# Reordering the per-head attention phase and spreading GpSimd's weight splits over it

## Chip, cores and metric

The kernel runs on the 8 cores of one Trainium2 chip. Each core takes 4 of the 32 sequences (128 tokens by 128 features each); weights are replicated, and the cores exchange nothing. The metric is the device time of the slowest core, in microseconds. The engines are TensorE (PE, its weight loads PEld), VectorE (DVE), ScalarE (ACT), GpSimd (POOL) and SyncE (SP, which issues every DMA here).

## What is computed

The reference is two layers on x of shape (32, 128, 128), each an attention block and a feed-forward block with residuals; every block reads a layer norm of x:

```python
x = x + L0_xattn(layernorm(x), ctx)   # one head, the 32 largest scores of a row, softmax
x = x + L0_ffn(layernorm(x))          # per-feature relu networks
x = x + L1_xattn(layernorm(x), ctx)   # 16 heads of 64, softmax(q k / 8) v, output projection, tanh gate
x = x + L1_ffn(layernorm(x))          # 8 experts 128 -> 512 -> 128, gelu, two chosen by a softmax gate
```

Two parts matter here. The third block is the per-head phase: for each of 4 sequences and 16 heads a 128x128 score tile, its softmax, the product with the values, and then one projection of all 1024 head features of a sequence. In the fourth every expert runs on every token, and its output is weighted by the gate. The experts' weights are scaled and written as a pair of float16 tensors (a high part and the remainder), and each product is made of three float16 matmuls.

## The kernel before, in words

Each engine has its own program, written out by hand; the engines are joined by semaphores. An engine never passes an instruction that waits, so the order in each program decides what is late.

**Per-head phase.** A unit n (0 to 7, `UNITS`) is half of the heads of a sequence: sequence j = n // 2, half g = n % 2. It has two groups u = 2n and 2n+1 of four heads each, 16 in all. A group passes through: TensorE `scores` (both groups of a unit at once, L477), VectorE `maxima(u)` (L1023), ScalarE `exps(u)` (L794, four exponentials with their sums), VectorE `reciprocal(u)` (L1030), GpSimd's normalisation (L323), TensorE `turn_p(u)` (transposes, L499), VectorE `copy_p(u)` (L1037), then TensorE `values(n)` (L508) for both groups, and `copy_o(n)` by ScalarE (L804) or, for unit 5, by VectorE (L1135). TensorE's loop over n does scores(n+1), at n = 3 and 5 `project` of a whole sequence (8 chunks, L524), turn_p(2n), values(n-1), turn_p(2n+1). VectorE's loop (L1114 to L1133) does, for n = 1 to 5: reciprocal(2n+1), maxima(2n+2), then maxima(2n+3) and `update_c` (adds the projection to x, L1053) for n = 3 and 5, copy_p(2n), for even n only now maxima(2n+3), reciprocal(2n+2), copy_p(2n+1). At n = 5 it starts `norm_d(0)` (L1061), the statistics and Newton steps of the next layer norm for sequences 0 and 1; `go_on` puts some of these tiny steps between the others, and the last step, `apply`, writes xn. After the loop, L1141 onwards, come the last groups.

**Experts.** 16 steps s: pair p = s // 8 of sequences, expert s % 8. A step is layer1 (12 matmuls, TensorE), gelu (4 on ScalarE, L849), the high part (ScalarE, L863), the remainder `split_h` (VectorE, L1170), layer2 (24 matmuls, L584 to L586) and `combine` (VectorE, L1186). Between them VectorE runs the gates and `norm_d(1)` for the second pair, whose xn TensorE transposes in `turn_d(1)` after layer1(6).

**GpSimd.** Its program is: splits of experts 0 to 3 (six instructions each in `split_expert`, L279: four TENSOR_SCALAR and two TENSOR_TENSOR) among the early phases, then 16 normalisations with one bias addition ahead of the fifth, then the splits of experts 4 to 7, 24 instructions. `layer1` waits until its expert's split has ended (`e_split`).

Of the kernel before, what the change touches and what calls it, by code (L numbers as in the profile page):

```python
# [21 lines left out]
ALU = mybir.AluOpType  # L22
# [6 lines left out]
J = B // CORES  # L29
# [7 lines left out]
CH = HEADS * DH // P  # L37
DVE_H = 6
PE_H = INNER - DVE_H
UNITS = 2 * J  # L40
E, HID = 8, 512
# [19 lines left out]
R_BO, R_BOUT, R_BC, R_WOUT, R_WIN, NR = range(6)  # L61
# [17 lines left out]
def build(nc, t, out):  # L79
    with ExitStack() as ctx:  # L80
        def sb(name, shape, dt=F32):
            return ctx.enter_context(nc.sbuf_tensor(name, shape, dt))
# [4 lines left out]
        def blk(a, j, n=1):  # L87
            return a[:, P * j:P * (j + n)]
# [5 lines left out]
        rows = sb("rows_sb", [P, NR * P])  # L94
# [47 lines left out]
        tgate = sb("tgate", [P, 1])  # L142
        boC = sb("boC", [P, P])
# [37 lines left out]
        def bank(b):  # L181
            return ps[:, b, :]

        def pair(a, p):
            return a[:, HALF * p:HALF * (p + 1)]
# [30 lines left out]
        c_s, c_max, c_exp, c_rec, c_norm, c_t, c_tc, c_pv, c_o, c_out, bias_c, x_c = map(sem, (  # L216
            "c_s", "c_max", "c_exp", "c_rec", "c_norm", "c_t", "c_tc", "c_pv", "c_o", "c_out", "bias_c", "x_c"))
# [10 lines left out]
        E_A, E_B, E_C = 1, 3, 4  # L228
# [38 lines left out]
        @block.gpsimd  # L267
        def _(pool):
            own = Own(pool, pool_own)
            pool.memset(eps[:, 0:1], LN_EPS)  # L270
            pool.memset(eps[:, 1:2], LN_EPS * LN_EPS).then_inc(eps_ok, 1)
            pool.wait_ge(ld_wa, 16)
            pool.wait_ge(ld_cols, 16)
            pool.tensor_tensor(diag[:, :, :], ident.unsqueeze(1).to_broadcast([P, PE_H, P]),
                               cols[:, C_W2:C_W2 + PE_H].unsqueeze(2).to_broadcast([P, PE_H, P]),
                               ALU.mult).then_inc(b_diag, 1)


            def split_expert(e):  # L279
                w1, w2 = w1raw[:, e, :], w2raw[:, e, :]  # L280
                pool.wait_ge(ld_e[e], 32)
                one = own.did(pool.tensor_scalar(w1, w1, float(W1SCALE), 0.0, ALU.mult, ALU.add))  # L282
                two = own.did(pool.tensor_scalar(w2, w2, float(W2SCALE), 0.0, ALU.mult, ALU.add))
                own.after(one)
                three = own.did(pool.tensor_scalar(w1hi[:, e, :], w1, 1.0, 0.0, ALU.mult, ALU.add))
                own.after(two)
                four = own.did(pool.tensor_scalar(w2hi[:, e, :], w2, 1.0, 0.0, ALU.mult, ALU.add))
                own.after(three)
                pool.tensor_tensor(w1lo[:, e, :], w1, w1hi[:, e, :], ALU.subtract)  # L289
                own.after(four)  # L290
                pool.tensor_tensor(w2lo[:, e, :], w2, w2hi[:, e, :], ALU.subtract).then_inc(e_split, 1)  # L291

            def add_bias(bias, normed, mark):

                pool.wait_ge(xn_ok, normed)
                xv = x[:, :].rearrange("p (j d) -> p j d", j=J)
                pool.tensor_tensor(xv, xv, bias.unsqueeze(1).to_broadcast([P, J, P]), ALU.add).then_inc(mark, 1)

            pool.wait_ge(ld_rows, 16)
            pool.wait_ge(a_wvo, 1)  # L300
            own.did(pool.tensor_tensor(boA[:, :], blk(wvo, 1), blk(rows, R_BO), ALU.add))
            own.after()
            add_bias(boA[:, :], J, bias_a)
            for e in range(E_A):
                split_expert(e)

            add_bias(blk(rows, R_BOUT), 2 * J, bias_b)
            for e in range(E_A, E_B):
                split_expert(e)
            pool.wait_ge(tg_ok, 1)  # L310
            own.did(pool.tensor_scalar(boC[:, :], blk(rows, R_BC), tgate[:, 0:1], 0.0, ALU.mult, ALU.add))

            pool.wait_ge(xn_ok, 3 * J)
            for e in range(E_B, E_C):
                split_expert(e)
            for u in range(2 * UNITS):
                if u == 4:
                    own.after()
                    add_bias(boC[:, :], 3 * J, bias_c)

                pool.wait_ge(c_rec, u + 1)
                pv = pr[:, u % 4, :].rearrange("p (a n) -> p a n", n=P)
                pool.tensor_tensor(pv, pv, prec[:, u % 4, :].unsqueeze(2).to_broadcast([P, 4, P]),  # L323
                                   ALU.mult).then_inc(c_norm, 1)
            for e in range(E_C, E):
                split_expert(e)


        @block.tensor
        def _(pe):  # L330
# [59 lines left out]
            for j in range(J):  # L390
                ins = pe.matmul(blk(bank(VA), j), blk(ctxT, j), wvo[:, 0:P], start=True, stop=True)
# [34 lines left out]
            for p in range(2):  # L426
                pe.wait_ge(xT_ok, 3 + p)
                for b in (SB_DVE, SB):
                    ins = pe.matmul(ps[M * p:M * (p + 1), b, 0:HALF], win, pair(x32, p), start=True, stop=True)
# [11 lines left out]
            for p in range(2):  # L441
                for i in range(JP):
                    ins = pe.matmul(blk(bank(OB[p]), i), blk(gB[M * p:M * (p + 1), :], i),
                                    rows[M * p:M * (p + 1), R_WOUT * P:(R_WOUT + 1) * P], start=True, stop=True)
# [54 lines left out]
            def turn_p(u):  # L499

                pe.wait_ge(c_norm, u + 1)
                if u >= 2:
                    pe.wait_ge(c_tc, u - 1)
                for a in range(4):
                    ins = pe.transpose(blk(bank(PT[u % 2]), a), blk(pr[:, u % 4, :], a), ident)  # L505
                ins.then_inc(c_t, 1)
# [14 lines left out]
                                        blk(pts[:, (2 * n + e) % 4, :], a), start=True, stop=True)  # L521
                ins.then_inc(c_pv, 1)

            def project(j):  # L524
                pe.wait_ge(c_o, 2 * j + 2)
                if j == 0:
                    pe.wait_ge(ld_wo, 16)
                if j >= 1:

                    pe.wait_ge(x_c, j)  # L530
                if j == J - 1:

                    pe.wait_ge(d_lgs, 1)
                for c in range(CH):
                    ins = pe.matmul(blk(bank(OUT), j % JP), oT[:, j % 2, c, :], wo[:, c, :], start=(c == 0), stop=(c == CH - 1))  # L535
                ins.then_inc(c_out, 1)


            def split_mm(dst, wh, wl, ah, al):
# [101 lines left out]
            queries_1(3)  # L641
            for n in range(1, UNITS - 1):
                scores(n + 1)
                if n >= 3 and n % 2 == 1:
                    project((n - 3) // 2)
                turn_p(2 * n)
                values(n - 1)
                turn_p(2 * n + 1)
            project(J - 2)
            turn_d(0)  # L650
            turn_p(2 * UNITS - 2)
            values(UNITS - 2)
# [2 lines left out]
            values(UNITS - 1)  # L655
            logits(0)
            layer1(1)
            project(J - 1)
            for s in range(STEPS):
                if s + 2 < STEPS:  # L660
                    layer1(s + 2)
# [209 lines left out]
        def _(dve):  # L871
            own = Own(dve, dve_own)
# [150 lines left out]
            def maxima(u):  # L1023
                dve.wait_ge(c_s, u + 1)
                if u >= 4:
                    dve.wait_ge(c_exp, u - 3)
                dve.tensor_reduce(nmax[:, u % 4, :], bank(u % 4).rearrange("p (a n) -> p a n", n=P), AX_X,  # L1027
                                  ALU.min).then_inc(c_max, 1)

            def reciprocal(u):  # L1030
                dve.wait_ge(c_exp, u + 1)
                if u >= 4:

                    dve.wait_ge(c_norm, u - 3)
                dve.reciprocal(prec[:, u % 4, :], psums[:, u % 4, :]).then_inc(c_rec, 1)  # L1035
# [55 lines left out]
            def go_on(steps, n=1):  # L1091
                for _ in range(n):
                    next(steps, None)
# [19 lines left out]
            steps = iter(())  # L1113
            for n in range(1, UNITS - 2):  # L1114
                updates = n >= 3 and n % 2 == 1
                reciprocal(2 * n + 1)
                go_on(steps)
                maxima(2 * n + 2)
                go_on(steps)
                if updates:  # L1120
                    maxima(2 * n + 3)
                    update_c((n - 3) // 2)
                if n == 2 * JP + 1:
                    steps = norm_d(0)
                    go_on(steps)
                copy_p(2 * n)
                go_on(steps, 4)
                if not updates:
                    maxima(2 * n + 3)
                    go_on(steps)  # L1130
                reciprocal(2 * n + 2)
                go_on(steps, 3)
                copy_p(2 * n + 1)  # L1133
                go_on(steps, 3)
# [4 lines left out]
                                  tgate[:, 0:1], None, ALU.mult).then_inc(c_o, 1)  # L1139

            u = 2 * UNITS - 4  # L1141
            reciprocal(u + 1)
            maxima(u + 2)
            maxima(u + 3)
            go_on(steps, 2)
            copy_o(UNITS - 3)
# [91 lines left out]
            steps = norm_d(1)  # L1238
            for s in range(STEPS):
                last = s + 2 == STEPS - 1  # L1240
# [73 lines left out]
```

## Time and profile before

| what | value |
|---|---|
| runs | 142.4, 142.2, 141.87 us; median 142.2 us |
| the profiled execution | 142.37 us |
| its span on the slowest core (3) | 140.5 us |
| spans of the 8 cores | 138.7 to 140.5 us |
| per-head phase on core 3 | about 45 to 86 us |
| expert phase on core 3 | about 84 to 139 us |

The span runs from the first to the last instruction of a core; the execution's own time holds 1.9 us more around it. In the rows below a time is a start in microseconds from the span's start, "busy" is time in which an engine had an instruction in flight, and the bracket at the end of a row is the idle time of the engine just before it and what ended it.

### The profile page before, as it was taken

The page shows a single profiled execution, that of the slowest core. Times are in us where ns is not written, and L with a number is a line of the kernel's source. Part 1 is how long each engine was busy: PE and PEld are TensorE (multiplying, and loading weights), DVE is VectorE, ACT ScalarE, POOL GpSimd, SP SyncE. Part 2 cuts the span into 40 slices and gives each one's busy share as a digit, 9 for nine tenths or more (in the row PEclk, how much of TensorE's full clock was granted, in tenths as well). Part 3 has the DMA queues.
Part 4 walks back from the last instruction along what each step waited for, and adds up shares of the span by engine and source line. Part 5 has one row for each costly group of instructions (what it writes and reads, how often), then busy time and mean ns, then how long its engine had stood idle before and what let it go on. Part 6 is the DMA issues. An engine that isn't in the chain of part 4 may idle for free.

```text
span 140.5 us, 3215 instructions; the slowest of 8 cores (138.7 to 140.5 us)
## 1 busy us (share of the span) xinstructions
PE 123.2 (88%) x1136; PEld 94.9 (68%) x1136; DVE 104.5 (74%) x308; ACT 102.2 (73%) x290; POOL 65.8 (47%) x76
## 2 busy tenths in 40 slices
PE   0199998879999999899997799988859999999993
PEld 0067544346446687698795588868756999989992
DVE  0775995769561798657769993999999986956683
ACT  4146997668387784789775778996736899997960
POOL 0060407799809377534442479999993000000000
PEclk9999999999999999999999999999986999999999
DMA  4950099999300000000000000000000000100001
GB/s 111 198 211 0 0 272 292 312 321 331 125 0 0 0 0 7 0 0 7 2 0 0 5 0 0 0 5 0 0 0 7 0 5 0 37 5 2 0 5 37
DMA packets 4208, 8.07 MB, mean 57 GB/s; under 512 B 600, under 2 KB 1120, under 8 KB 4192
## 3 DMA queue, kind: packets, MB, share of 16 engines
q1 hardware_dynamic: 4192, 7.86, 18.8%
q8 instruction: 9, 0.15, 0.4%
q14 instruction: 7, 0.06, 0.2%
HBM read 7.60 MB, written 0.26 MB: 56 GB/s over the span
## 4 chain that ended last, share of the span: by engine, by line
PE 53%; DVE 21%; ACT 12%; issue 6%; DMA 4%; POOL 1%; SPq 1%; DVEq 0%
ACT pr L800 5%; DMA ctxT_sb<-ctxT 4%; PE ps L584 4%; PE ps L355 4%; PE ps L585 4%; PE ps L586 4%; DVE kT L1170 4%; PE ps L436 3%; PE ps L540 3%; PE ps L494 3%; PE ps L542 3%; PE ps L541 3%; PE ps L535 3%; PE ps L473 3%; PE ps L505 3%
## 5 line engine op out<-in xcount | busy, mean ns | idle before, releaser
L800 ACT ACTIVATE pr<-ps,nmax 128x128 f32<-128x128 f32 x64 | 22.8, 379 | 9.5 <-DVE nmax L1027 9.5
L323 POOL TENSOR_TENSOR pr<-pr,prec 128x512 f32<-128x512 f32 x16 | 16.6, 1040 | 18.7 <-DVE prec L1035 18.7
L849 ACT ACTIVATE kT<-ps,cols_sb 128x256 f32<-128x256 f32 x44 | 17.6, 476 | 5.8 <-PE ps L542 5.5
L584 PE MATMUL ps<-w2hi,kT 128*128 128x128 f16 x88 | 15.5, 220 | 3.1 <-DVE vA L1186 2.1
L540 PE MATMUL ps<-xhi,w1hi 128*128 128x256 f16 x64 | 18.0, 282 | 0.0
L541 PE MATMUL ps<-xlo,w1hi 128*128 128x256 f16 x64 | 18.0, 282 | 0.0
L542 PE MATMUL ps<-xhi,w1lo 128*128 128x256 f16 x64 | 18.0, 282 | 0.0
L1170 DVE TENSOR_TENSOR kT<-kT 128x1024 f16<-128x1024 f32 x10 | 12.7, 1269 | 4.0 <-ACT kT L863 3.9
L586 PE MATMUL ps<-w2hi,kT 128*128 128x128 f16 x88 | 15.6, 221 | 0.0
L585 PE MATMUL ps<-w2lo,kT 128*128 128x128 f16 x88 | 15.5, 221 | 0.0
L800 ACT ACTIVATION_READ_ACCUMULATOR pr<-ps,nmax 128x1 f32 x64 | 14.0, 218 | 0.0
L1027 DVE TENSOR_REDUCE nmax<-ps 128x4 f32<-128x512 f32 x16 | 10.6, 681 | 3.7 <-PE ps L494 3.7
L505 PE MATMUL ps<-wa_sb,pr 128*128 128x128 f32 x64 | 10.3, 283 | 2.3 <-POOL pr L323 2.3
L863 ACT ACTIVATE kT<-kT 128x1024 f16<-128x1024 f32 x11 | 11.6, 1055 | 0.7
L584 PEld LDWEIGHTS ps<-w2hi,kT 128*128 128x128 f16 x88 | 8.7, 99 | 4.2 <-ACT vC L863 2.3
L1042 DVE COPY pts<-ps 128x512 f32<-128x512 f32 x16 | 10.9, 678 | 0.4 <-PE ps L505 0.3
L291 POOL TENSOR_TENSOR w2lo<-w2raw,w2hi 128x512 f16<-128x512 f32 x8 | 10.4, 1296 | 0.0
L289 POOL TENSOR_TENSOR w1lo<-w1raw,w1hi 128x512 f16<-128x512 f32 x8 | 10.2, 1276 | 0.0
L336 PE MATMUL ps<-wa_sb,xn 128*128 128x128 f32 x16 | 4.1, 326 | 7.0 <-DMA wa_sb<-wa 6.3
L505 PEld LDWEIGHTS ps<-wa_sb,pr 128*128 128x128 f32 x64 | 6.9, 140 | 4.7 <-POOL pr L323 3.8
L282 POOL TENSOR_SCALAR w1raw<-w1raw 128x512 f32<-128x512 f32 x8 | 6.0, 750 | 8.6 <-DMA w2raw<-w 4.8
L494 PE MATMUL ps<-kT,qT 64*128 64x128 f32 x128 | 9.3, 285 | 0.0
(145 smaller groups left out, 341.4 us busy)
## 6 DMA issues: line engine op xcount, KB each, us to landing
w1raw<-w SPq DMA_DIRECT2D x8, 256.0 KB, 7.5
w2raw<-w SPq DMA_DIRECT2D x8, 256.0 KB, 7.9
wk_sb<-wk SPq DMA_DIRECT2D x1, 512.0 KB, 7.4
wv_sb<-wv SPq DMA_DIRECT2D x1, 512.0 KB, 5.6
wq_sb<-wq SPq DMA_DIRECT2D x1, 512.0 KB, 6.8
wo_sb<-wo SPq DMA_DIRECT2D x1, 512.0 KB, 9.6
wa_sb<-wa SPq DMA_DIRECT2D x1, 384.0 KB, 5.1
rows_sb<-rows SPq DMA_DIRECT2D x1, 320.0 KB, 6.6
```

The source lines that it names most:

```text
L323: pool.tensor_tensor(pv, pv, prec[:, u % 4, :].unsqueeze(2).to_broadcast([P, 4, P]), ALU.mult).then_inc(c_norm, 1)
L494: ins = pe.matmul(blk(bank(2 * (n % 2) + e), a), qT[r, 4 * g + a, P * j:P * (j + 1)], kT[r, 4 * g + a, P * j:P * (j + 1)], start=True, sto ...
L505: ins = pe.transpose(blk(bank(PT[u % 2]), a), blk(pr[:, u % 4, :], a), ident)
L540: pe.matmul(dst, wh, ah, start=True, stop=False)
L541: pe.matmul(dst, wh, al, start=False, stop=False)
L542: return pe.matmul(dst, wl, ah, start=False, stop=True)
L584: pe.matmul(result(s, i), hh, w2hi[:, e, w], start=(c == 0), stop=False)
L585: pe.matmul(result(s, i), hh, w2lo[:, e, w], start=False, stop=False)
L586: ins = pe.matmul(result(s, i), hl, w2hi[:, e, w], start=False, stop=(c == HC - 1))
L800: ins = act.activation(blk(pr[:, u % 4, :], a), blk(bank(u % 4), a), ACT.Exp, scale=-1.0, bias=nmax[:, u % 4, a:a + 1], accum_out=psums[:, ...
L849: act.activation(hid[s % 3][:, c, :], bank(L1[c])[:, 0:HALF], ACT.Gelu, scale=1.0 / W1SCALE, bias=cols[:, C_MB1 + k:C_MB1 + k + 1]).then_i ...
L1170: dve.tensor_tensor(hlo[s % 3], hid[s % 3], hhi[s % 3], ALU.subtract).then_inc(d_hlo, 1)
```

## The change

VectorE, in the loop: maxima(2n+2) comes ahead of reciprocal(2n+1), and maxima(2n+3) follows for every n ahead of copy_p(2n). After the loop maxima(14) comes ahead of reciprocal(13). TensorE: `project` takes a unit and does four chunks of the accumulation; it stands in every iteration from n = 2 on, and only the second half signals `c_out`. GpSimd: the six instructions of a split become a generator; for experts 4 to 7 the first three run ahead of the first normalisation, one more behind each of the 16, and the last five after them. No DMA is moved.

```diff
-            def split_expert(e):
+            def split_steps(e):
...
+            def split_last():
+                for e in range(E_C, E):
+                    yield from split_steps(e)
...
+            last = split_last()
+            for _ in range(3):
+                next(last)
             for u in range(2 * UNITS):
                 if u == 4:
-                    own.after()
+                    own.after(gated)
                     add_bias(boC[:, :], 3 * J, bias_c)
 
                 pool.wait_ge(c_rec, u + 1)
                 pv = pr[:, u % 4, :].rearrange("p (a n) -> p a n", n=P)
                 pool.tensor_tensor(pv, pv, prec[:, u % 4, :].unsqueeze(2).to_broadcast([P, 4, P]),
                                    ALU.mult).then_inc(c_norm, 1)
-            for e in range(E_C, E):
-                split_expert(e)
+                next(last, None)
+            for _ in last:
+                pass
...
-            def project(j):
-                pe.wait_ge(c_o, 2 * j + 2)
-                if j == 0:
+            def project(n):
+                j, g = divmod(n, 2)
+                pe.wait_ge(c_o, n + 1)
+                if n == 0:
                     pe.wait_ge(ld_wo, 16)
-                if j >= 1:
+                if j >= 1 and g == 0:
 
                     pe.wait_ge(x_c, j)
-                if j == J - 1:
+                if n == UNITS - 2:
 
                     pe.wait_ge(d_lgs, 1)
-                for c in range(CH):
+                for c in range(4 * g, 4 * (g + 1)):
                     ins = pe.matmul(...)
-                ins.then_inc(c_out, 1)
+                if g == 1:
+                    ins.then_inc(c_out, 1)
...
                 scores(n + 1)
-                if n >= 3 and n % 2 == 1:
-                    project((n - 3) // 2)
+                if n >= 2:
+                    project(n - 2)
                 turn_p(2 * n)
                 values(n - 1)
                 turn_p(2 * n + 1)
-            project(J - 2)
+            project(UNITS - 3)
...
-            project(J - 1)
+            project(UNITS - 2)
+            project(UNITS - 1)
...
                 updates = n >= 3 and n % 2 == 1
+                maxima(2 * n + 2)
+                go_on(steps)
                 reciprocal(2 * n + 1)
                 go_on(steps)
-                maxima(2 * n + 2)
-                go_on(steps)
+                maxima(2 * n + 3)
                 if updates:
-                    maxima(2 * n + 3)
                     update_c((n - 3) // 2)
...
                 copy_p(2 * n)
                 go_on(steps, 4)
-                if not updates:
-                    maxima(2 * n + 3)
-                    go_on(steps)
                 reciprocal(2 * n + 2)
...
             u = 2 * UNITS - 4
+            maxima(u + 2)
             reciprocal(u + 1)
-            maxima(u + 2)
             maxima(u + 3)
```

## Rows read from the trace of the kernel before

**Rows 1.** The page, part 1: busy us, share of the span and instructions of each engine.
```profile
PE 123.2 (88%) x1136; PEld 94.9 (68%) x1136; DVE 104.5 (74%) x308; ACT 102.2 (73%) x290; POOL 65.8 (47%) x76
```

**Rows 2.** Windows, core 3: stretch, its length, busy of each engine, PE clock, DMA share, GB/s.
```profile
40.00:55.00 15.00, 14.79 (x105) 10.20 (x105) 10.04 (x26) 10.98 (x44) 8.89 (x11) 1.00 0.00 0
60.00:65.00 5.00, 5.00 (x57) 4.37 (x56) 3.36 (x9) 4.16 (x22) 2.08 (x2) 1.00 0.02 5
75.00:80.00 5.00, 3.09 (x33) 2.18 (x30) 4.84 (x13) 2.69 (x16) 2.04 (x2) 1.00 0.01 3
100.00:105.00 5.00, 2.94 (x39) 2.57 (x36) 4.90 (x10) 2.63 (x5) 5.00 (x7) 0.96 0.00 0
110.00:120.00 10.00, 9.98 (x132) 9.33 (x131) 8.44 (x24) 9.13 (x20) 0.00 (x0) 1.00 0.01 2
```

**Rows 3.** Waits: who waited for whom; us in total, times, longest.
```profile
PE ps L584 <- DVE vA L1186: 2.1, 1, 2.1
PE ps L584 <- DVE kT L1170: 0.8, 1, 0.8
```

**Rows 4.** Timeline of GpSimd, the splits of experts 4 to 7: start, us, instruction.
```profile
83.18 0.62 POOL L282 TENSOR_SCALAR w1raw<-w1raw 128x512 f32<-128x512 f32 x1
...
98.87 1.16 POOL L291 TENSOR_TENSOR w2lo<-w2raw,w2hi 128x512 f16<-128x512 f32 x1
...
104.48 2.20 POOL L291 TENSOR_TENSOR w2lo<-w2raw,w2hi 128x512 f16<-128x512 f32 x1
```

**Rows 5.** Timeline of VectorE, expert phase.
```profile
101.10 0.56 DVE L1084 SCALAR_TENSOR_TENSOR newt<-newt,var 128x2 f32<-128x2 f32 x1
...
106.74 0.16 DVE L1084 SCALAR_TENSOR_TENSOR newt<-newt,var 128x2 f32<-128x2 f32 x1
...
107.55 0.60 DVE L901 TENSOR_SCALAR xn<-x_res,mv,rstd 128x128 f32<-128x128 f32 x2
```

**Rows 6.** Timeline of ScalarE, the gelus of steps 3, 7 and 15, and the second pair's xhi.
```profile
93.21 1.57 ACT L849 ACTIVATE kT<-ps,cols_sb 128x256 f32<-128x256 f32 x4
...
108.57 0.39 ACT L815 ACTIVATE xhi<-ps 128x256 f16<-128x256 f32 x1 [0.24 <-PE ps L336]
...
110.30 1.57 ACT L849 ACTIVATE kT<-ps,cols_sb 128x256 f32<-128x256 f32 x4 [0.40 <-PE ps L542]
...
133.00 1.57 ACT L849 ACTIVATE kT<-ps,cols_sb 128x256 f32<-128x256 f32 x4
```

**Rows 7.** Timeline of VectorE, per-head phase.
```profile
49.85 0.17 DVE L1035 RECIPROCAL prec<-psums 128x4 f32<-128x4 f32 x1
...
75.02 1.00 DVE L1087 SCALAR_TENSOR_TENSOR newt<-newt 128x2 f32<-128x2 f32 x1
...
77.30 1.29 DVE L1027 TENSOR_REDUCE nmax<-ps 128x4 f32<-128x512 f32 x2
...
78.77 0.74 DVE L1138 TENSOR_SCALAR oT<-ps,tgate 128x512 f32<-128x512 f32 x1
...
80.11 1.30 DVE L901 TENSOR_SCALAR xn<-x_res,mv,rstd 128x128 f32<-128x128 f32 x2
```

**Rows 8.** Timeline of GpSimd, the normalisations of groups 0 and 1, 8 and 9.
```profile
49.01 2.13 POOL L323 TENSOR_TENSOR pr<-pr,prec 128x512 f32<-128x512 f32 x2 [2.39 <-DVE prec L1035]
...
65.30 1.04 POOL L323 TENSOR_TENSOR pr<-pr,prec 128x512 f32<-128x512 f32 x1 [1.35 <-DVE prec L1035]
67.29 1.04 POOL L323 TENSOR_TENSOR pr<-pr,prec 128x512 f32<-128x512 f32 x1 [0.95 <-DVE prec L1035]
```

**Rows 9.** Timeline of ScalarE, the first exponential of group 10.
```profile
67.83 0.37 ACT L800 ACTIVATE pr<-ps,nmax 128x128 f32<-128x128 f32 x1 [0.84 <-DVE nmax L1027]
```

**Rows 10.** Timeline of TensorE, the third sequence's projection.
```profile
79.57 2.05 PE L535 MATMUL ps<-wo_sb,oT 128*128 128x128 f32 x16 [0.36 <-DVE oT L1138]
```

**Rows 11.** Windows, cores 0 and 5: the same stretch of the expert phase.
```profile
102.00:107.00 5.00, 2.81 (x36) 2.45 (x36) 4.86 (x11) 2.62 (x5) 4.53 (x5) 1.00 0.01 3
...
102.00:107.00 5.00, 4.10 (x36) 3.04 (x36) 4.90 (x12) 2.06 (x5) 4.00 (x4) 0.71 0.00 0
```

More of the change, by code:

```diff
@@ L282, in split_expert @@
                 one = own.did(pool.tensor_scalar(w1, w1, float(W1SCALE), 0.0, ALU.mult, ALU.add))
+                yield
                 two = own.did(pool.tensor_scalar(w2, w2, float(W2SCALE), 0.0, ALU.mult, ALU.add))
+                yield
                 own.after(one)
                 three = own.did(pool.tensor_scalar(w1hi[:, e, :], w1, 1.0, 0.0, ALU.mult, ALU.add))
+                yield
                 own.after(two)
                 four = own.did(pool.tensor_scalar(w2hi[:, e, :], w2, 1.0, 0.0, ALU.mult, ALU.add))
+                yield
                 own.after(three)
                 pool.tensor_tensor(w1lo[:, e, :], w1, w1hi[:, e, :], ALU.subtract)
+                yield
                 own.after(four)
                 pool.tensor_tensor(w2lo[:, e, :], w2, w2hi[:, e, :], ALU.subtract).then_inc(e_split, 1)
+                yield
+            def split_expert(e):
+                for _ in split_steps(e):
+                    pass
+            def split_last():
+                for e in range(E_C, E):
+                    yield from split_steps(e)
             def add_bias(bias, normed, mark):
@@ L310, in _ @@
             pool.wait_ge(tg_ok, 1)
-            own.did(pool.tensor_scalar(boC[:, :], blk(rows, R_BC), tgate[:, 0:1], 0.0, ALU.mult, ALU.add))
+            gated = own.did(pool.tensor_scalar(boC[:, :], blk(rows, R_BC), tgate[:, 0:1], 0.0, ALU.mult, ALU.add))
             pool.wait_ge(xn_ok, 3 * J)
@@ L324, in _ @@
                                    ALU.mult).then_inc(c_norm, 1)
-            for e in range(E_C, E):
-                split_expert(e)
+                next(last, None)
+            for _ in last:
+                pass
         @block.tensor
```

## The prediction, made before the result was known

> **What bounds the kernel now.** I read the busy shares of the page first: PE is busy for 123.2 of 140.5 us, no other engine above 74% [rows 1]. So the question is where TensorE is not at work, and the windows answer it. In the middle of the per-head phase (60 to 65 us) it is busy all 5.00 us; at that phase's end (75 to 80) 3.09 of 5; in the expert phase 2.94 of 5 between 100 and 105, and 9.98 of 10 from 110 on [rows 2]. In both bad stretches VectorE is the full engine (4.84 and 4.90 of 5). The waits name the worst two of the expert phase: layer2 waits 2.1 us for a combine and 0.8 for a remainder, both by VectorE [rows 3].
>
> Why VectorE is late there is seen by laying the two timelines side by side. GpSimd's 24 last split instructions fill 83.18 to 106.7 without a pause [rows 4]. A Newton step on 2 elements a partition takes 0.56 us at 101.10 and 0.16 us at 106.74, when GpSimd has ended [rows 5]. The same is seen in the per-head phase: the step at 75.02 lasts 1.00 us, the rest of a normalisation, and two applications take 1.30 us beside a normalisation [rows 7] against 0.60 free [rows 5]. Operations that read only PSUM are not stretched: maxima at 77.30, 0.645 each, run into a normalisation [rows 7]. So an operation of VectorE with its inputs in SBUF waits out the instruction that GpSimd has in flight, and one from PSUM doesn't.
>
> **Part 1: the splits leave the expert phase (gain).** From the gelu of step 3 (93.21) to that of step 7 (110.30) are 17.1 us for four steps; from step 7 to step 15 (133.00) eight steps take 22.7, or 2.84 each [rows 6]. The later steps carry the second pair's gates and bias products, so they are a fair measure of the earlier ones with no GpSimd beside them. Four steps at 2.84 are 11.35; the high part of the second pair's x, which only the early steps have, is 0.39 with 0.24 of waiting for its transposes [rows 6], and I take 0.5 of these 0.6 as not hidden. Gain 17.1 - 11.35 - 0.5 = 5.2 us. Bounds: at least the two named waits, 2.9 [rows 3]; at most 5.7. I take 5.2, for TensorE is full at that pace [rows 2], and nothing else in these steps differs. Of the 24 instructions five stay behind the last normalisation: three of 0.6 and two of 1.15 [rows 4], 4.1 us, over before or in the first gate operations, as before. Experts 4 to 7 are split far ahead of their layer1.
>
> **Part 2: the splits enter the per-head phase (cost).** Normalisations 8 and 9 start 1.99 us apart [rows 8]. One takes 1.04; with a TENSOR_SCALAR behind it 1.64, with a TENSOR_TENSOR 2.2 [rows 4]. Per expert six of them average 1.04 + 0.78 = 1.82, so GpSimd keeps up, and only behind a TENSOR_TENSOR is a normalisation up to 0.2 late. At the start there is a real queue: normalisations 0 and 1 ran back to back [rows 8], and now 0.6, 1.15, 1.15 and 0.6 stand between the first five, which makes numbers 3 and 4 some 1.2 late. I take nothing for it: TensorE has the first half projection (half of 2.05, about 1.0) [rows 10] to do in the hole at group 4, work that it did later before, and from there GpSimd recovers 0.5 a group. Without that cover it costs 1.2. The three instructions ahead of normalisation 0 take 1.8 of its idle 2.39 [rows 8]; expert 4's weights have landed (the DMA share is 0.00 from 40 to 55 [rows 2]). `own.after(gated)` names an instruction long done: nothing.
>
> The cost is at the end, where VectorE, already full, runs norm_d(0). Its 13 small steps and two applications have SBUF inputs. Going through the new order from 72 us: one step meets normalisation 12, as before; the next now meets the split behind it (+0.4). Then maxima(14), first now, ends at about 77.9, as before, and reciprocal(13) comes 0.65 later than it did, so normalisation 13 runs from about 78.1 to 79.15. The two Newton steps ahead of copy_o(5) wait for it (+0.5) and for the TENSOR_TENSOR behind it (+1.0). Copy_o(5) moves from 78.77 to about 80.3 [rows 7]; copy_p(12), normalisation 14, xn and copy_p(13) behind it move by the same 1.5 or so; normalisation 15 queues behind another TENSOR_TENSOR (+0.3, more than the free gap). layer1(0) and all behind it: +1.9. Bounds: if no further step is caught, nothing is lost, and the waits of part 3 are gained, 1.5; if each of the 12 steps that are free now is caught, 12 x (0.56 - 0.16) = 4.8 [rows 5], and with 0.65 and 0.2 from the order, 5.6. I take +1.9, nearer the free end, since between 72 and 77 GpSimd still pauses.
>
> **Part 3: order of maxima, halves of the projection.** ScalarE waits 0.84 us for a maximum once a unit [rows 9], and this wait goes, some five times. But what comes next is late then: TensorE, which is full in these stretches [rows 2]. The halves do not change its work, only even it out; at the end the half left in front of turn_d(0) is 1.0 shorter [rows 10], but turn_d(0) then waits for xn, late by part 2. I take zero for both; between -1.5 (most of TensorE's 5 - 3.09 = 1.91 of idle time from 75 to 80 [rows 2], were VectorE never late) and +0.65 (reciprocal behind a maximum where its exponentials were already done). In project(4) the new wait for the second update of x has behind it turn_p(12) and all of TensorE; the update is done some 3 us before.
>
> The Trainium skill (Trainium Kernel Development and Optimization, section Best Practices) says that distance to the roofline is judged by weight-load busy, not matmul busy. By it TensorE has some 13% left in 60 to 65 us (4.37 of 5.00 [rows 2]), and the five waits of 0.84 could pay in full, 4.2 us; that is rival C below, by its own rows.
>
> **Sum.** 142.37 - 5.2 + 1.9 = 139.1 for the profiled execution; it stands 0.17 above the median of the runs, so 139.0 (rounded up). Own range 137.6 to 140.4.
>
> **Rivals.**
> A, slower: the lock follows the splits in full. Each Newton step of norm_d(0) is caught: +5.6 in the head, and the gates, started later beside the leftover five splits, cut the gain to about 4.3, midway between its bounds: 142.4 + 5.6 - 4.3 = 143.7. It decides from the point where the head loses more than the expert phase gains. For: GpSimd will be busy 1.82 of some 2.2 us, and one step of VectorE is caught by each of its instructions in the expert phase. Against: most steps sit in runs behind copies from PSUM, and GpSimd pauses until the next reciprocal.
> B, the expert phase gives back only its two named waits, 2.9, because ScalarE's high part or the gates hold layer2 next: 142.4 + 1.9 - 2.9 = 141.4, 141.2 by the median. For: ScalarE is busy 9.13 of 10 at full pace [rows 2]. Against: that pace is 2.84.
> C, the per-head phase gains: ScalarE no longer waits, TensorE isn't the bound that its busy time suggests, and norm_d(0) is hidden: 142.4 - 5.2 - 1.5 = 135.7; with all 4.2 of it, 133. Against: the 5.00 of 5.00.
> D, the clock: TensorE would have over 3 us of idle time between 77.8 and 83. In the stretch 102 to 107, about where core 3 shows its one wait of 2.1 [rows 3], core 5 was granted 0.71 and took 4.10 us of busy time for 36 matmuls, core 0 at 1.00 took 2.81 [rows 11]. The same 1.3 on the path at layer1(0): 140.4.
> That the edit does nothing (GpSimd blocked until the phase's end anyway) has no room: it idles between normalisations.
>
> **Chances.** Forecast 0.48, A 0.12, B 0.14, C 0.12, D 0.14. A measurement tells about 0.5% from no change, 0.7 us. Faster (below 141.5): forecast, C and D, and over half of B, less their tails, 0.79; within 0.10; slower 0.11, which is A. The range 136.4 to 141.8 leaves out A and the far side of C.
>
> **What would show it.** Right: GpSimd nearly without pauses from 49 to 85 and done by about 90; newt steps of 0.16 after that; gelu starts of steps 3 to 7 at 2.8 to 2.9 apart; copy_o(5) over 1 us later than now. Wrong: gelus still 4 us apart (B), newt steps of 0.5 or more all through 72 to 83 (A), exponentials back to back with the phase ending earlier than before (C), a granted clock under 1 in the slices after 80 (D).

## The result

The changed kernel takes 138.92 us (median of 4 runs, 138.04 to 139.35) against 142.3 us for the kernel before beside it; the ratio is 0.9731, with a 95% interval of 0.9676 to 0.9786. The forecast was 139.0. The profiled execution took 139.02 us, its span 137.2 us on core 7. Some executions of a program are slower as a whole, with cores of one die at a lower granted clock, and the ratios leave these out.

The spans of single cores differ by up to 2 us for a reason outside the change: the first normalisation of the per-head phase (called the head here) starts anywhere between 47.2 and 49.1 us, in both kernels. A mark inside the phase takes that out. In the table, and wherever the text below says when a gelu, a normalisation, copy_o(5) or the end comes, the time is counted from the start of this normalisation 0 on the same core. On all eight cores of the kernel before the end of the span then stands at 91.46 to 91.53, so a difference of 0.1 us can be read.

| us after normalisation 0 | before | after, clock holds (cores 1, 3) | after, clock falls (core 7) |
|---|---|---|---|
| normalisation 12 | 25.90 | 25.53 | 25.53 |
| copy_o(5) | 29.70 | 31.09 | 31.09 |
| gelu of step 0 | 35.22 | 36.84 | 38.08 |
| gelu of step 3 | 44.15 | 45.6 | 46.84 |
| gelu of step 7 | 61.24 | 57.3 | 58.56 |
| end of the span | 91.5 | 87.5 | 88.75 |

So the head phase became 1.6 us longer, the expert phase 5.35 us shorter between steps 3 and 7, and on some cores the clock took up to 1.2 us more.

### The profile page after: what moved, and what is told of

Same layout as the page of the kernel before. It is cut to its first block, busy times and chain, and to the rows that moved or that the text cites. A ratio compares the mean times of both kernels' runs of the same rounds, so it can differ in the third digit from the quotient of the medians.

```text
span 137.2 us, 3215 instructions; the slowest of 8 cores (134.9 to 137.2 us)
## 1 busy us (share of the span) xinstructions
PE 122.2 (89%) x1136; PEld 95.0 (69%) x1136; DVE 98.1 (71%) x308; ACT 102.0 (74%) x290; POOL 60.2 (44%) x76
## 4 chain that ended last, share of the span: by engine, by line
PE 67%; DVE 9%; ACT 7%; POOL 5%; DMA 5%; issue 4%; SPq 1%; DVEq 0%; POOLq 0%
PE ps L604 5%; PE ps L606 5%; PE ps L605 5%; PE ps L560 5%; PE ps L561 5%; PE ps L562 5%; DMA ctxT_sb<-ctxT 5%; PE ps L537 4%; PE ps L523 4%; PE ps L373 4%; PE ps L554 4%; PE ps L454 3%; PE ps L512 3%; POOL pr L340 3%; PE ps L481 3%
## 5 line engine op out<-in xcount | busy, mean ns | idle before, releaser
L562 PE MATMUL ps<-xhi,w1lo 128*128 128x256 f16 x64 | 17.4, 273 | 0.0
L561 PE MATMUL ps<-xlo,w1hi 128*128 128x256 f16 x64 | 17.4, 272 | 0.0
L560 PE MATMUL ps<-xhi,w1hi 128*128 128x256 f16 x64 | 17.4, 272 | 0.0
L1188 DVE TENSOR_TENSOR kT<-kT 128x1024 f16<-128x1024 f32 x10 | 12.2, 1225 | 5.4 <-ACT kT L884 5.3
L604 PE MATMUL ps<-w2hi,kT 128*128 128x128 f16 x88 | 15.3, 219 | 0.1
L606 PE MATMUL ps<-w2hi,kT 128*128 128x128 f16 x88 | 15.3, 219 | 0.0
L523 PE MATMUL ps<-wa_sb,pr 128*128 128x128 f32 x64 | 10.9, 296 | 1.6 <-POOL pr L340 1.5
L554 PE MATMUL ps<-wo_sb,oT 128*128 128x128 f32 x64 | 8.9, 285 | 1.1 <-DVE oT L1156 1.1
L537 PE MATMUL ps<-pts,vC 128*64 128x128 f32 x128 | 9.6, 298 | 0.2 <-DVE pts L1063 0.2
L354 PEld LDWEIGHTS ps<-wa_sb,xn 128*128 128x128 f32 x16 | 2.4, 159 | 10.1 <-DMA wa_sb<-wa 6.7
L296 POOL TENSOR_TENSOR w2lo<-w2raw,w2hi 128x512 f16<-128x512 f32 x8 | 9.3, 1160 | 0.0
```

The lines of the kernel that those rows point to most:

```text
L537: ins = pe.matmul(blk(ps[DH * e:DH * (e + 1), PV, :], a), vC[:, 2 * j:2 * j + 2, :].rearrange("p c n -> p (c n)")[:, DH * h:DH * (h + 1)], ...
L560: pe.matmul(dst, wh, ah, start=True, stop=False)
L561: pe.matmul(dst, wh, al, start=False, stop=False)
L562: return pe.matmul(dst, wl, ah, start=False, stop=True)
L604: pe.matmul(result(s, i), hh, w2hi[:, e, w], start=(c == 0), stop=False)
L606: ins = pe.matmul(result(s, i), hl, w2hi[:, e, w], start=False, stop=(c == HC - 1))
```

## The profile after

The waits of the changed kernel on core 7 (who waited for whom; total us, times, longest) no longer name layer2; what TensorE waits for now is at the head's end:

```profile
PE ps L523 <- POOL pr L340: 1.5, 2, 1.2
PE ps L554 <- DVE oT L1156: 1.1, 1, 1.1
PE ps L354 <- DVE xn L922: 0.6, 1, 0.6
```

The windows of core 7 (columns as in [rows 2]):

```profile
75.00:80.00 5.00, 2.86 (x31) 2.14 (x29) 4.86 (x12) 2.73 (x17) 2.76 (x4) 1.00 0.02 3
80.00:85.00 5.00, 4.08 (x30) 3.37 (x30) 4.67 (x12) 2.11 (x5) 3.96 (x5) 0.75 0.00 0
100.00:105.00 5.00, 5.00 (x70) 4.74 (x67) 3.92 (x13) 4.24 (x9) 0.00 (x0) 1.00 0.01 3
110.00:120.00 10.00, 10.00 (x139) 9.50 (x137) 8.44 (x28) 9.53 (x22) 0.00 (x0) 1.00 0.05 15
```

From 100 to 105 TensorE went from 2.94 to 5.00 of 5 busy, with GpSimd at 0.00 where it was 5.00 [rows 2]. In 75 to 80 it is a little emptier than before, and in the stretch behind it the granted clock is 0.75. GpSimd's timeline shows where its work went: the first row is normalisation 0, the next two are the first and last of the five leftover splits.

```profile
48.45 1.04 POOL L340 TENSOR_TENSOR pr<-pr,prec 128x512 f32<-128x512 f32 x1 [0.65 <-DVE prec L1056]
...
84.76 0.61 POOL L284 TENSOR_SCALAR w2raw<-w2raw 128x512 f32<-128x512 f32 x1
...
87.62 1.15 POOL L296 TENSOR_TENSOR w2lo<-w2raw,w2hi 128x512 f16<-128x512 f32 x1
```

The five end at 88.8; before, 24 of them ended at 106.7 [rows 4]. The gelus, the same three as in [rows 6], and VectorE's tiny steps:

```profile
95.29 1.56 ACT L870 ACTIVATE kT<-ps,cols_sb 128x256 f32<-128x256 f32 x4
...
107.01 1.57 ACT L870 ACTIVATE kT<-ps,cols_sb 128x256 f32<-128x256 f32 x4
...
129.66 1.57 ACT L870 ACTIVATE kT<-ps,cols_sb 128x256 f32<-128x256 f32 x4
```
```profile
75.07 0.54 DVE L1102 TENSOR_TENSOR newt<-newt 128x2 f32<-128x2 f32 x1
...
77.86 0.64 DVE L1105 SCALAR_TENSOR_TENSOR newt<-newt,var 128x2 f32<-128x2 f32 x1
78.54 1.08 DVE L1108 SCALAR_TENSOR_TENSOR rstd<-newt 128x2 f32<-128x2 f32 x1
79.54 0.74 DVE L1156 TENSOR_SCALAR oT<-ps,tgate 128x512 f32<-128x512 f32 x1
...
102.19 0.16 DVE L1105 SCALAR_TENSOR_TENSOR newt<-newt,var 128x2 f32<-128x2 f32 x1
```

Steps 3 to 7 take 11.72 us, 2.93 each, and steps 7 to 15 take 22.65, 2.83 each, which was 22.70 before: the early steps now run nearly at the pace of the late ones. The Newton step at 102.19 takes 0.16 where the one at 101.10 took 0.56 [rows 5]. The three at 75.07, 77.86 and 78.54 pay instead: 0.54 + 0.64 + 1.08 for three operations of 0.16, that is 1.8 us on a VectorE that is busy 4.86 of 5. The 0.64 among them comes from the new order and not from the splits, as the orders alone show below.

## Experiments

The theory was that one resource explains both halves of the result: a VectorE operation with its inputs in SBUF waits out the GpSimd instruction in flight, and the change moves that collision from the expert phase into the head phase. The rivals were that the two orders (maxima, halves of the projection) bring the gain, or that they cause the head's loss.

**GpSimd's part alone** (the diff of the block of GpSimd and nothing else):

> Only GpSimd's part: splits between normalisations, VectorE and TensorE in the order of before. Theory (the VectorE-GpSimd lock is moved from the expert phase into the head phase, and all of the gain is that): from normalisation 0 to the end of the span 87.6 us on a core whose clock holds (before 91.5, changed kernel 87.55), within 0.5; gelu of step 3 to gelu of step 7 11.7 (before 17.1); gelu 0 at 36.6 to 37.2 after normalisation 0. Rival 1 (the orders of maxima and projection pay for the head's cost and are a good part of the gain): at least 1 us longer than the changed kernel, 88.6 or more. Rival 2 (the early maxima cost time at the head's end): 87.0 or less.

Measured: 140.52 us, ratio to before 0.9836 (0.9802 to 0.9871). Gelu 3 to gelu 7 takes 11.73, so the whole gain of the expert phase belongs to this part. But on cores whose clock holds gelu 0 comes at 37.5, outside the theory's 36.6 to 37.2, and the end at 88.2, just outside its 87.6 within 0.5. That is 0.7 later than with the orders, short of rival 1's 1 us. The orders are no bystanders.

**The orders alone** (the diff of VectorE and TensorE, GpSimd as before):

> Only the orders of VectorE and TensorE: maxima first, projection by halves; GpSimd as before. Theory: same as before, 91.5 us from normalisation 0 to the end within 0.5; gelu 3 to gelu 7 again 17.1. Rival 1 (the orders gain): 90.5 or less. Rival 2 (they cost): 92 or more.

Measured: 142.68 us (median of the seven executions that the ratio uses; of all eleven it is 143.51), ratio 0.997 (0.9931 to 1.0009), no difference that can be told. In the profiled execution cores 6 and 7, at a granted clock of 0.96, end at 95.5 and 95.3; on the other six gelu 0 comes at 34.82 (before 35.22) and the end at 91.04 to 91.10. The orders gain 0.4 us alone, and gelu 3 to gelu 7 stays at 17.09. The 0.4 is made of two parts: normalisation 12 comes 0.86 earlier (25.04 against 25.90), and from there to copy_o(5) it takes 0.46 more (4.26 against 3.80), since the first Newton step ahead of copy_o(5) waits for normalisation 13 (0.64 in place of 0.15) although no split stands there.

**No splits, before and after.** In both kernels the splits of experts 4 to 7 are left out and the weights of experts 0 to 3 are used for them:

```diff
-                pe.wait_ge(e_split, e + 1)
+                pe.wait_ge(e_split, min(e + 1, E_C))
...
-                    split_mm(..., w1hi[:, e, w], w1lo[:, e, w], ...)
+                    split_mm(..., w1hi[:, e % E_C, w], w1lo[:, e % E_C, w], ...)
```

> The kernel before with the splits of experts 4 to 7 left out; those experts are computed with the weights of experts 0 to 3, the same instructions on the same sizes. Theory (lock): gelu 3 to gelu 7 11.7, gelu 0 at 35.2 after normalisation 0 as before, to the end 91.45 - 5.35 = 86.1, perhaps 0.3 less by the gates. Rival (TensorE's or ScalarE's order makes the steps 4 us long): above 89.

> The changed kernel with the splits of experts 4 to 7 left out, weights of experts 0 to 3 in their place. Theory: what the head loses in the changed kernel (gelu 0 at 36.8 after normalisation 0 against 35.2) is the splits' work: gelu 0 at 35.2 or earlier, end at 86.0, and TensorE's clock doesn't fall at 80 to 88 us on any core. Rival (the new order of maxima and reciprocals is what costs): gelu 0 at 36.5 or later.

Measured (one execution each), before without splits: gelu 0 at 35.23, gelu 3 to gelu 7 in 11.74, end at 85.9 (137.32 us). ScalarE's timeline of core 1, the gelus of steps 3 and 7:

```profile
93.57 1.55 ACT L847 ACTIVATE kT<-ps,cols_sb 128x256 f32<-128x256 f32 x4
...
105.31 1.57 ACT L847 ACTIVATE kT<-ps,cols_sb 128x256 f32<-128x256 f32 x4
```

After without splits: gelu 0 at 34.82, end at 85.5 (136.53 us), and a mean clock of 0.999 or 1.000 on all eight cores. Both came out as the theory has it. In the expert phase the splits cost 5.35 us; in the head of the changed kernel they cost 36.84 - 34.82 = 2.0, of which 0.5 before normalisation 12 (25.53 against 25.04) and 1.3 between it and copy_o(5) (5.56 against 4.26). The difference of the two kernels without splits, 0.4, is again the orders'.

These two runs also take away TensorE's wait for the split weights (`e_split`), so a rival is left: layer1 could have been late because its weights were. The trace of the kernel before speaks against it. This is TensorE's first matmul of layer1(7) on core 3:

```profile
109.71 0.27 PE L540 MATMUL ps<-xhi,w1hi 128*128 128x256 f16 x1
```

The last split had ended at 106.7 [rows 4], 3.0 us earlier. The layer1 of experts 4, 5 and 6 start at 96.56, 99.95 and 105.05, and their splits had ended at 87.8, 93.3 and 100.0. TensorE never waited for a split.

**Which of the two orders** (the changed kernel, TensorE's program of before):

> The changed kernel with TensorE's program of before: the projection whole, every second unit. It tells which of the two orders brings the 0.65 us that the changed kernel has over the kernel with GpSimd's part alone (end at 87.55 against 88.2 after normalisation 0, on cores at full clock). Theory (the halves fill the hole that GpSimd's queue makes at groups 3 and 4, where normalisation 12 came 1.1 later without them): normalisation 12 at 26.3 to 26.6, end at 88.0 to 88.4. Rival (the early maxima bring it): normalisation 12 at 25.5 to 25.7, end at 87.6.

Measured: normalisation 12 at 26.65, gelu 0 at 37.96, end at 88.6 on cores whose clock holds. The halves are worth 1.1 us to the changed kernel, and the early maxima, without the halves, cost 0.4 (88.6 against 88.2 with GpSimd's part alone). The cost lies behind normalisation 12, which comes at the same time in both (26.62 and 26.65); normalisation 13 comes 0.63 later, behind the maxima that now stand ahead of its reciprocal. The one execution took 141.57 us: the clock fell on four cores and cost them 1.4 to 2.3, so on the slowest core the halves were worth more than 1.1. TensorE's timeline shows the hole; the first row is core 7 of this kernel:

```profile
57.83 0.66 PE L523 MATMUL ps<-wa_sb,pr 128*128 128x128 f32 x4 [1.07 <-POOL pr L340]
```

and these are core 7 of the changed kernel at the same place:

```profile
57.40 1.16 PE L554 MATMUL ps<-wo_sb,oT 128*128 128x128 f32 x8
58.55 0.66 PE L523 MATMUL ps<-wa_sb,pr 128*128 128x128 f32 x4
```

GpSimd's queue makes TensorE wait 1.07 us for normalisation 4; the first half projection, 8 records in about 1.1 us, fills it. Whole, it comes a unit later and on the path.

**TensorE kept busy.** In the changed kernel the clock fell on six of the eight cores. Their idle stretches at the head's end were filled with dummy transposes into a free corner of PSUM:

```diff
+            def keep_busy(count):
+                pe.wait_ge(c_exp, 14)
+                for _ in range(count):
+                    pe.transpose(blk(bank(TURN_D[0]), JP), ident, ident)
...
                 values(n - 1)
+                if n == UNITS - 2:
+                    keep_busy(7)
                 turn_p(2 * n + 1)
+            keep_busy(6)
             project(UNITS - 3)
```

> The changed kernel with 13 dummy transposes of the identity into a free PSUM corner: 7 ahead of TensorE's wait for normalisation 13, 6 ahead of its wait for copy_o(5). Theory (the granted clock falls on some cores because TensorE stands idle at the head's end): granted clock 1.00 on all 8 cores, normalisation 0 to the end 87.55 to 87.9 on all of them (changed kernel 87.54 to 88.75), so the slowest core 0.5 to 1.0 us earlier. Rival (the fall has nothing to do with the idle stretch): clocks of 0.987 on several cores as before. If the dummies stand in the way, gelu 0 comes later than 36.9 after normalisation 0 on cores at full clock.

Measured: 138.44 us, ratio to before 0.9719 (0.9682 to 0.9757); granted clock 1.000 on all eight cores, and the end at 87.49 to 87.56 on every one. In all four executions no core lost clock, 32 of 32; of the changed kernel's 32 cores in four executions, 23 did. Windows of core 7 of the changed kernel stand above (0.75); core 3 of this one:

```profile
75.00:80.00 5.00, 4.58 (x47) 3.81 (x46) 4.86 (x11) 2.73 (x16) 3.15 (x4) 1.00 0.01 3
80.00:85.00 5.00, 3.68 (x36) 2.84 (x35) 4.97 (x13) 2.59 (x9) 3.56 (x5) 1.00 0.00 0
```

The useful work is the same and no earlier; only the clock differs. TensorE's rows of the changed kernel tell what a fall costs. The values of unit 6 on core 7, then on core 3, where the clock held:

```profile
78.54 0.66 PE L523 MATMUL ps<-wa_sb,pr 128*128 128x128 f32 x4 [1.18 <-POOL pr L340]
80.33 1.16 PE L554 MATMUL ps<-wo_sb,oT 128*128 128x128 f32 x8 [1.14 <-DVE oT L1156]
...
83.25 1.98 PE L537 MATMUL ps<-pts,vC 128*64 128x128 f32 x16
```
```profile
82.54 1.09 PE L537 MATMUL ps<-pts,vC 128*64 128x128 f32 x16
```

The 16 records take 1.09 at full clock, and 1.98 here. The first two rows show idle stretches, 1.18 and 1.14, ahead of it. Both kernels were timed against before in different sets of runs, and the gain in time is not settled: the medians differ by 0.5 us, the ratios to before (0.9731 and 0.9719) by less than 0.2, and their intervals overlap. The ends counted from normalisation 0 are what shows it.

**Pausing the splits** at the point where VectorE runs its Newton steps (splits behind normalisations 0 to 11 only):

```diff
-                next(last, None)
+                if u < 2 * UNITS - 4:
+                    next(last, None)
```

> The changed kernel, but no split instruction behind normalisations 12 to 15; nine are left for after the last. Theory: of the 2.0 us that the splits cost in the head, the 1.3 after normalisation 12 (Newton steps caught) comes back: copy_o(5) at 29.9 after normalisation 0 (changed kernel 31.09), gelu 0 at 35.5; the nine leftover instructions, 7 us, catch gate operations and give 0.3 to 0.8 of it back: end at 86.6 to 87.2. Rival (order of VectorE at the end, not the lock): copy_o(5) stays at 30.8 or later.

Measured: copy_o(5) at 29.79, gelu 0 at 35.31, end at 86.8 to 86.9; 137.98 us (2 runs), ratio 0.9679 (0.9634 to 0.9725). The head gives back 1.53 us. From gelu 0 to gelu 3 it takes 9.5 instead of 8.75: the nine leftover instructions catch the gates' operations. VectorE's timeline, core 2:

```profile
78.86 0.16 DVE L1109 SCALAR_TENSOR_TENSOR rstd<-newt 128x2 f32<-128x2 f32 x1
...
88.60 2.21 DVE L1238 TENSOR_TENSOR gm<-cols_sb,gif 128x16 f32<-128x16 f32 x2
```

The step that took 1.08 in the changed kernel takes 0.16, and the two small comparisons of the gate take 2.21, which took 0.26 there.

**Copy_o(5) ahead of the last two Newton steps**, in the changed kernel and together with the pause:

```diff
-            go_on(steps, 2)
             copy_o(UNITS - 3)
             copy_p(u)
+            go_on(steps, 2)
             reciprocal(u + 2)
```

> The changed kernel with copy_o(5) and copy_p(12) of VectorE ahead of the last two Newton steps before them. Theory: the projection no longer waits for steps that the lock holds, copy_o(5) at 29.4 after normalisation 0; but xn needs these steps, and turn_d(0) stays at about its time: gelu 0 within 0.3 of 36.84. Rival (copy_o is what sets the end of the head): gelu 0 a full us earlier, 35.8.

> Both edits together. Theory: as the pause alone within 0.4, end at 86.4 to 87.2 after normalisation 0; no fall of the clock, as TensorE's idle stretches are shorter, so about 1.5 us less than the changed kernel on the slowest core. Rival: no better than the changed kernel, since the leftover splits return the cost in the expert phase.

Measured, alone: copy_o(5) at 29.4, 1.7 us earlier, gelu 0 at 36.65 and the end at 87.3 on cores whose clock holds, both 0.2 earlier. The one execution took 139.16 us, as the clock fell on three cores, which end at 88.8. TensorE, core 3, shows the wait that takes the old one's place:

```profile
78.78 1.06 PE L554 MATMUL ps<-wo_sb,oT 128*128 128x128 f32 x8
81.01 0.30 PE L354 MATMUL ps<-wa_sb,xn 128*128 128x128 f32 x1 [1.17 <-DVE xn L922]
```

The projection no longer waits, and the transposes of xn do. With the pause: end at 86.6, 137.48 us, ratio 0.9637 (0.9589 to 0.9686), clocks of 0.999 and 1.000 throughout.

**No splits at the start:**

```diff
-                next(last, None)
+                if u >= 3:
+                    next(last, None)
```

> The changed kernel with no split instruction behind normalisations 0 to 2; eight are left for the end. Theory (the 0.5 us that the splits cost before normalisation 12 is the queue at the start): normalisation 12 at 25.0 to 25.1 (changed kernel 25.53, without splits 25.04), and because the sequence of splits is shifted by three, TENSOR_SCALARs stand behind 13 and 14, so copy_o(5) comes another 0.5 earlier; the end gives 0.3 to 0.6 back in the gates. Rival (the queue forms anywhere): normalisation 12 still at 25.4 or later.

Measured: normalisation 12 at 25.98, later than in the changed kernel (25.53) and not earlier; gelu 0 at 36.52, end at 88.0 to 88.1, 139.0 us in one execution. The theory of this run fell: the queue is not made by the start alone. Its other half held, as from normalisation 12 to copy_o(5) it takes 5.02 in place of 5.56. With three steps fewer at the start two TENSOR_TENSORs stand behind normalisations 4 and 5, right after the bias addition. Why that costs more was not followed further.

**The shortest pause**, splits skipped behind normalisations 12 and 13 only, with copy_o(5) first:

```diff
-                next(last, None)
+                if u not in (12, 13):
+                    next(last, None)
```

> Copy_o(5) ahead of the last two Newton steps, and no split behind normalisations 12 and 13 only; seven are left at the end in place of nine. Theory: behind 14 and 15 VectorE works from PSUM and is not caught, so the head is that of the longer pause (gelu 0 at 35.1 after normalisation 0) and the gates are caught by 1.2 us less of GpSimd: end at 86.1 to 86.5 (longer pause 86.5). Rival: the split behind 14 catches xn, gelu 0 at 35.6 or later and the end above 86.7.

Measured: 137.24 us, ratio to before 0.9617 (0.9579 to 0.9655), end at 86.34 to 86.39. Gelu 0 is 0.3 later than with the long pause (35.39 against 35.07), since the instruction behind normalisation 14 catches the second half of xn, which the theory had put at nothing, and gelu 3 is 0.2 earlier. It is the fastest of all here, though the intervals of the two pauses overlap.

## Why the prediction was right, and where its steps missed

*Part 1, the expert phase.* Forecast 5.2 us, measured 5.35 (17.09 against 11.74). Reading the free pace from the later steps of the same kernel [rows 6] was enough; the kernel before without splits shows that nothing but the splits made the early steps long. The two waits named in [rows 3] add up to 2.9, little more than half, for a reason that the prediction did not see. Core 3, whose page it read, was granted 0.76 from 102 to 107 (core 5 had 0.71 [rows 11]), and the slowed matmuls hid a third wait. TensorE's next wait for VectorE on core 0, whose clock held, and then on core 3:

```profile
107.88 0.49 PE L336 MATMUL ps<-wa_sb,xn 128*128 128x128 f32 x2 [1.74 <-DVE xn L901]
```
```profile
108.03 0.50 PE L336 MATMUL ps<-wa_sb,xn 128*128 128x128 f32 x2 [0.22 <-DVE xn L901]
```

On core 0 TensorE waits 0.84, 2.07 and 1.74 between gelu 3 and gelu 7, 4.65 of the 5.35. The other 0.7 stands in no wait of the engine.

*Part 2, the head.* Forecast 1.9 at layer1(0) (its own steps, 1.5 "or so" and 0.3, make 1.8), measured 1.6 against before at full clock. The steps are those named: one Newton step more caught behind normalisation 12, and two ahead of copy_o(5), by the normalisation (0.64 in place of 0.15) and by the TENSOR_TENSOR behind it (1.08 in place of 0.16), so that copy_o(5) comes 1.4 later (forecast 1.5). "Without that cover it costs 1.2" was the right step with too large a size: GpSimd's part alone has no cover, its normalisations 3 and 4 come 1.0 and 1.1 later than before, and normalisation 12 is 0.7 later (26.62 against 25.90). With the cover the queue is not free either, as the splits still cost 0.5 ahead of normalisation 12 (25.53 against 25.04 without them); the gain of the orders hides it. The five leftover splits end at 88.8 on core 7, where the gates begin at 89.08, so they catch none; on core 3, with the clock at full, they catch one small gate operation (0.48 in place of 0.16). Before, more of them were caught, and from gelu 0 to gelu 3 that is 0.2 us gained (8.75 against 8.93), which the sum did not have.

*Part 3, the orders, taken as zero: the term that was mis-sized.* GpSimd's part alone lengthens the head by 2.3 (gelu 0 at 37.5 against 35.2), and the orders take 0.7 of it back; without any splits they are worth 0.4. The reasoning that TensorE is full in the middle overlooked small holes: normalisation 12 comes at 25.04 in place of 25.90 once the orders are changed and no split is in the way, and TensorE's idle time up to there falls from 0.87 to 0.37. That is 0.5 of the 0.86; where the rest comes from was not followed. And the two orders are not alike. The halves are worth 1.1, part of it the cover that part 2 counted on, while the early maxima by themselves cost 0.4. Part 2 had this cost, as reciprocal(13) 0.65 later, and the halves' gain stood nowhere.

*Rival D came true beside the forecast, not in place of it.* It was priced at 1.3 and given 0.14; the clock fell on six cores of eight in the profiled execution, by 0.2 to 1.2 us each, and the time is the slowest core's. At full clock the kernel is 3.9 us shorter after normalisation 0 than before, where the sum had 3.3; the missing 0.6 is the head (0.3), the expert phase (0.15) and the gates (0.2). On core 7 the clock took 1.2 of the 3.9 back, and 2.8 were left. The remaining 0.6 of the measured 3.35 between the two profiled executions is chance: normalisation 0 starts at 48.45 on core 7, and started at 49.01 on the slowest core before. So the 139.0 came out through errors of opposite sign and some luck. A cost that can fall on any core belongs in the likeliest case when the time is the maximum over eight.

*Rivals A, B, C.* Not all Newton steps were caught (4 of 13, one of them also before), as GpSimd does pause until the next reciprocal: it sat idle 6.9 us before normalisations in all. The steps did go down to the free pace (B). C's mechanism, the exponentials no longer waiting, is there only in part: ScalarE's waits for maxima in the head fell from 9.5 to 7.5 us, yet TensorE stayed the bound: between normalisations 0 and 12 of the changed kernel it is idle for 0.43 of 25.53 us.

*The rule on SBUF inputs* was drawn too wide. The prediction has every operation of VectorE with its inputs in SBUF wait for GpSimd. But the reciprocals, whose one input is in SBUF, take 0.16 to 0.18 with a GpSimd instruction in flight, as the one at 49.85 does inside normalisation 0 and 1 [rows 7, rows 8], and BATCH_NORM_STATS2 on x takes 0.29 to 0.30 with GpSimd beside it and without. Those that are seen to wait are operations with two inputs in SBUF, and TENSOR_SCALARs from SBUF to SBUF. It changed no term of the sum, as the Newton steps and xn are of these kinds.

The Trainium skill (SBUF — State Buffer, section Who interferes with whom) says that a VectorE instruction with two SBUF inputs contends with a GpSimd instruction that reads SBUF, and that one in a mode that uses both ports does too, the first to issue blocking the other for its whole instruction; one with at most one SBUF input outside these modes does not contend. The traces agree: the Newton steps are stretched to 0.54 to 1.08, the reciprocals are not, and the maxima and copies out of PSUM stay at 0.66 to 0.69 with GpSimd beside them. It goes the other way too: the split at 104.48 takes 2.20 [rows 4], where such an instruction takes 1.16, as a remainder of VectorE began at 104.47.

## What to carry to other kernels

Where two engines lock each other out, moving work away is worth the pace of the steps that it frees, read from steps of the same kernel that run without it. Waits fall short of it (4.65 of 5.35 here), and far short on a core whose clock was lowered, for a slowed engine is busy where it would have waited (2.9 named on the page's core): compare the waits of several cores. What it costs at the new place depends on which operations stand there: put it beside operations from PSUM, and pause it for the few tiny operations on the path that read two tensors in SBUF; two skipped slots and one swap were worth another 1.2 us here. And when an engine's work is moved, look for the hole that the queue makes and put independent work of TensorE into it; if there is none, even useless work kept its clock here.

## What the hardware showed

TensorE's clock fell on cores after idle stretches of no more than 1.2 us each, with some work between them, and on identical programs: of the eight cores of the changed kernel, at the head's end, six were granted the lower of the two levels (1.2 and not 2.4 GHz) for a while and two were not. On five of the six the fall began 31.4 to 32.3 us after normalisation 0 and cost 0.2 to 0.5; on core 7 it began at 34.1, ahead of work without a pause, and cost 1.2. Core 0 and core 3 in the same two microseconds:

```profile
80.00:82.00 2.00, 2.00 (x10) 1.99 (x10) 2.00 (x5) 0.00 (x0) 1.58 (x2) 0.50 0.00 0
...
80.00:82.00 2.00, 1.41 (x10) 1.22 (x11) 2.00 (x5) 0.00 (x0) 1.35 (x2) 1.00 0.00 0
```

Both then had 10 matmul records in flight, in 2.00 and 1.41 us of busy time. With 13 dummy transposes, some 1.8 us of work, the fall was gone on all eight cores of the profiled execution. In the kernel before, a fall of the same kind at 102 to 107 [rows 11] cost nothing: core 5 and core 0 both end 91.5 us after normalisation 0, because VectorE, not TensorE, set the pace there: the slowed matmuls only filled TensorE's wait for xn, 1.74 on core 0.
